# Two half norms, biases folded later, first scores let in earlier, longer warming, in the first stage of a one-core layer

### What does this kernel compute?

```python
def _layernorm(x, axis=-1, eps=1e-05):
    m = jnp.mean(x, axis=axis, keepdims=True)
    v = jnp.var(x, axis=axis, keepdims=True)
    return (x - m) / jnp.sqrt(v + eps)
...
    # first half of the layer: L0
    q = x @ Wq.T + bq
    k = x @ Wk.T + bk
    v = x @ Wv.T + bv
    a = q @ k.T * scale + spatial_encoding + edge_encoding
    attn = jax.nn.softmax(a, axis=-1)
    return attn @ v
...
    # second half: L1, 4 heads, local_pattern = long_range_pattern = adj
    sig = jax.nn.sigmoid(f1[:, :, None] + f2[:, None, :])
    local_att = _masked_softmax(local_pattern[None] * sig, lmask)
    Xa = jnp.einsum('hij,hjd->hid', att, Xw)
    ...                      # batch norm, MLP, att again, ELU, MLP
...
    h = jnp.maximum(_layernorm(x, axis=-1), 0.0)
    x = x + _L0_gnn_ref(h, adj, adj, Wq, bq, Wk, bk, Wv, bv)
    h = jnp.maximum(_layernorm(x, axis=-1), 0.0)
    x = x + _L1_gnn_ref(h, adj, adj, ...)
```

### What does the change do?

The first 512 rows of x come in two transfers of 256 rows, each with a semaphore, and their statistics, power and normalisation are done as two halves of two tiles. The folding of the biases on TensorE moves from ahead of the first products to behind the fourth (its results now go to bank 6), and with it ScalarE's copies of them and the waits on these. The warming transposes before the weights are 22 where they were 14; the 8 and the 6 further on are gone. ScalarE normalises chunk 1 behind its second v copy, VectorE's statistics of chunks 1 to 3 stand at other places in its order (chunk 3's behind product 9, ahead of the ReLU rests of chunk 2). TensorE's first scores wait for the first 22 splits, and the second tile's for all 24. A semaphore of a later stage is replaced with one that exists, with no other change there.

```diff
@@ -394,8 +394,15 @@
         def _(sp):
 
             for g in range(NCH):
-                sp.dma_start(x_sb[:, TPC * g:TPC * (g + 1)],
-                             x[g * CH:(g + 1) * CH, :].rearrange("(t p) d -> p t d", p=P)).then_inc(x_in[g], 16)
+                if g == 0:
+
+                    for half, landed in ((0, x_in[0]), (1, x_more)):
+                        sp.dma_start(x_sb[:, 2 * half:2 * half + 2],
+                                     x[2 * half * P:2 * (half + 1) * P, :].rearrange("(t p) d -> p t d", p=P)
+                                     ).then_inc(landed, 16)
+                else:
+                    sp.dma_start(x_sb[:, TPC * g:TPC * (g + 1)],
+                                 x[g * CH:(g + 1) * CH, :].rearrange("(t p) d -> p t d", p=P)).then_inc(x_in[g], 16)
                 if g == 0:
                     for n, (w, landed) in enumerate(((wqT, wq_in), (wkT, wk_in))):
                         sp.dma_start(wqkv[:, n], w.rearrange("(c p) d -> p c d", p=P)).then_inc(landed, 16)
@@ -511,10 +518,14 @@
             pool.affine_select(out=ident[:], in_=ident[:], compare_op=ALU.not_equal, fill=1.0,
                                base=0, pattern=[[-1, P]], channel_multiplier=1).then_inc(const_ready, 1)
 
-            for g in range(NCH):
-                gs = slice(TPC * g, TPC * (g + 1))
-                pool.wait_ge(ln1_veps, g + 1)
-                pool.tensor_tensor(rstd1[:, gs], veps[:, gs], neg_half[:, gs], ALU.pow).then_inc(ln1_rstd, 1)
+            def row_rstd(n, ts):
+                pool.wait_ge(ln1_veps, n + 1)
+                pool.tensor_tensor(rstd1[:, ts], veps[:, ts], neg_half[:, ts], ALU.pow).then_inc(ln1_rstd, 1)
+
+            row_rstd(0, slice(0, 2))
+            row_rstd(1, slice(2, TPC))
+            for g in range(1, NCH):
+                row_rstd(g + 1, slice(TPC * g, TPC * (g + 1)))
 
             def copy_q(k, b):
                 pool.tensor_copy(qcur[:, b], qhl[:, :, tile_cols(k)]).then_inc(qcur_ready, 1)
@@ -650,13 +661,17 @@
             act.wait_ge(wqk_done, 1)
             act.activation(wqk_hl[:, 0:KC], bank[7].rearrange("p (c d) -> p c d", c=KC), ACT.Copy, scale=1.0 / 32
                            ).then_inc(wqk_headed, 1)
-            act.wait_ge(shift_done, 1)
-            act.activation(qbias[:], bank[3][:, 0:KC], ACT.Copy, scale=1.0 / 32).then_inc(qbias_ready, 1)
-            act.activation(qk_const[:], bank[3][:, KC:KC + 1], ACT.Copy, scale=1.0 / 16).then_inc(qk_const_ready, 1)
-            normalise_head(1)
-            act.wait_ge(qbias_ready, 1)
             for m in range(NP * NCH):
+                if m == TPC:
+                    act.wait_ge(qbias_ready, 1)
                 proj_head(m)
+                if m == 1:
+                    normalise_head(1)
+                if m == TPC - 1:
+                    act.wait_ge(shift_done, 1)
+                    act.activation(qbias[:], bank[6][:, KC:2 * KC], ACT.Copy, scale=1.0 / 32).then_inc(qbias_ready, 1)
+                    act.activation(qk_const[:], bank[6][:, 2 * KC:2 * KC + 1], ACT.Copy, scale=1.0 / 16
+                                   ).then_inc(qk_const_ready, 1)
                 if m % NP == TPC - 1 and m // NP + 1 < NCH:
                     relu_head(m // NP + 1)
                 if m % NP == NP - 1 and m // NP + 2 < NCH:
@@ -934,23 +949,20 @@
             def fold_biases():
                 for e in range(KC):
                     for a in range(KC):
-                        pe.matmul(bank[3][:, e:e + 1], wk_nat[:, a, e * P:(e + 1) * P], vec[:, BQ, a:a + 1],
+                        pe.matmul(bank[6][:, KC + e:KC + e + 1], wk_nat[:, a, e * P:(e + 1) * P], vec[:, BQ, a:a + 1],
                                   start=(a == 0), stop=(a == KC - 1))
                 for a in range(KC):
-                    last = pe.matmul(bank[3][:, KC:KC + 1], vec[:, BK, a:a + 1].broadcast_to([P, P]),
+                    last = pe.matmul(bank[6][:, 2 * KC:2 * KC + 1], vec[:, BK, a:a + 1].broadcast_to([P, P]),
                                      vec[:, BQ, a:a + 1], start=(a == 0), stop=(a == KC - 1))
                 last.then_inc(shift_done, 1)
 
             pe.wait_ge(const_ready, 3)
-            keep_warm(14, bank[7])
+            keep_warm(22, bank[7])
             transpose_weight(0, wq_in)
             transpose_weight(1, wk_in)
             fold_key_bias()
-            keep_warm(8, bank[2])
             transpose_h(0)
             fold_weights()
-            fold_biases()
-            keep_warm(6, bank[2])
             pe.wait_ge(w_split, 1)
             pe.wait_ge(wc_split, 1)
             for m in range(NP * NCH):
@@ -958,10 +970,10 @@
                 dst = bank[PROJ_BANKS[m % 6]]
                 if m % NP == 0:
                     pe.wait_ge(hT_split, KC * (g + 1))
-                if m == 3:
+                if m == TPC:
+
                     pe.wait_ge(qbias_ready, 1)
                     pe.wait_ge(qk_const_ready, 1)
-                if m == TPC:
                     pe.wait_ge(wqk_split, 1)
                 if m == 2 * NP:
                     pe.wait_ge(heads_in, 16 * 3 * H)
@@ -979,10 +991,13 @@
                             h, w = khl[:, KC * a + c, j * P:(j + 1) * P], wv_hl[:, KC * z + c]
                             last = pe.matmul(dst[:, 0:D + 2], h, w, start=(n == c == 0), stop=(n == 2 and c == KC - 1))
                 last.then_inc(proj_done, 1)
+                if m == TPC - 1:
+                    fold_biases()
                 if m % NP == TPC - 1 and g + 1 < NCH:
                     transpose_h(g + 1)
 
-            pe.wait_ge(proj_split, NP * NCH)
+
+            pe.wait_ge(proj_split, NP * NCH - KC)
 
 
             def scores(k, b, chunks):
@@ -1067,6 +1082,7 @@
                     project_w(k - 2)
 
             tile_b(0, 0, attended=False, norm=False)
+            pe.wait_ge(proj_split, NP * NCH)
             tile_b(1, 1, norm=False)
             tile_b(2, 0)
             tile_b(3, 1)
@@ -1310,20 +1326,21 @@
         @block.vector
         def _(dve):
 
-            def row_stats(g):
-                gs = slice(TPC * g, TPC * (g + 1))
-                dve.wait_ge(x_in[g], 16)
-                for t in range(TPC * g, TPC * (g + 1)):
+            def row_stats(ts):
+                for t in ts:
                     dve.bn_stats(bnst[:, 0, t], x_sb[:, t]).then_inc(ln1_stats, 1)
-                for t in range(TPC * g, TPC * (g + 1)):
+
+            def row_veps1(ts):
+                for t in ts:
                     dve.wait_ge(ln1_stats, t + 1)
                     dve.bn_aggr(mv1[:, t], bnst[:, 0, t]).then_inc(ln1_mv, 1)
-                dve.wait_ge(ln1_mv, TPC * (g + 1))
-                dve.tensor_scalar(veps[:, gs], mv1[:, gs, 1], LN_EPS, None, ALU.add).then_inc(ln1_veps, 1)
-
-            def normalise_rows(g):
-                dve.wait_ge(ln1_rstd, g + 1)
-                for t in range(TPC * g, TPC * (g + 1)):
+                dve.wait_ge(ln1_mv, ts[-1] + 1)
+                cs = slice(ts[0], ts[-1] + 1)
+                dve.tensor_scalar(veps[:, cs], mv1[:, cs, 1], LN_EPS, None, ALU.add).then_inc(ln1_veps, 1)
+
+            def normalise_rows(n, ts):
+                dve.wait_ge(ln1_rstd, n + 1)
+                for t in ts:
                     dve.tensor_scalar(hn_all[:, t], x_sb[:, t], mv1[:, t, 0:1], rstd1[:, t:t + 1],
                                       ALU.subtract, ALU.mult).then_inc(hn_all_ready, 1)
 
@@ -1350,12 +1367,18 @@
 
             def normalise_bias(g):
                 gs = slice(TPC * g, TPC * (g + 1))
-                dve.wait_ge(ln1_rstd, g + 1)
+                dve.wait_ge(ln1_rstd, g + 2)
                 dve.scalar_tensor_tensor(nbias1[:, gs], mv1[:, gs, 0], -1.0, rstd1[:, gs], ALU.mult, ALU.mult
                                          ).then_inc(nbias_ready, 1)
 
-            row_stats(0)
-            normalise_rows(0)
+            dve.wait_ge(x_in[0], 16)
+            row_stats((0, 1))
+            row_veps1((0, 1))
+            dve.wait_ge(x_more, 16)
+            row_stats((2, 3))
+            row_veps1((2, 3))
+            normalise_rows(0, (0, 1))
+            normalise_rows(1, (2, 3))
             dve.wait_ge(w_headed, 1)
             dve.tensor_tensor(wv_hl[:, KC:2 * KC, 0:D], wqkv[:, 2], wv_hl[:, 0:KC, 0:D].bitcast(F32), ALU.subtract
                               ).then_inc(w_split, 1)
@@ -1363,22 +1386,29 @@
             dve.scalar_tensor_tensor(wv_hl[:, KC:2 * KC, D:D + 2], bank[6][:, 0:KC].unsqueeze(2).broadcast_to([P, KC, 2]),
                                      1.0 / 16, wv_hl[:, 0:KC, D:D + 2].bitcast(F32), ALU.mult, ALU.subtract
                                      ).then_inc(wc_split, 1)
+            dve.wait_ge(x_in[1], 16)
+            row_stats((4, 5))
             relu_rest(0)
-            row_stats(1)
+            row_stats((6, 7))
+            row_veps1(range(TPC, 2 * TPC))
             dve.wait_ge(wqk_headed, 1)
```

(22 more changed lines are left out.)

### Where does the old version spend its time?

One profiled execution on the slowest core, in us unless ns is written; L12 is line 12 of the kernel. 1 busy time (PEld: TensorE's weight loads), 2 busy tenths in 40 slices (PEclk: granted clock), 3 DMA queues, 4 the chain that ended last, 5 costly groups with the idle time before them and its releaser, 6 DMA issues.

```text
span 725.8 us, 17893 instructions
## 1 busy us (share of the span) xinstructions
PE 674.0 (93%) x7181; PEld 602.1 (83%) x7181; DVE 564.0 (78%) x952; ACT 435.5 (60%) x564; POOL 170.6 (24%) x187
## 2 busy tenths in 40 slices
PE   8999999999999957999899999899999999999995
PEld 7878888888888846888788888788887699999994
DVE  4869888888888869999999999999995934333335
ACT  4733433433434578999999999999994502211212
POOL 1610000000000044444544444544430000000000
PEclk9999999999999997999999999999999999999999
DMA  6106353353353674777777777778638099999993
GB/s 216 76 0 233 116 200 148 119 197 146 123 200 140 255 274 168 291 312 290 312 302 312 302 308 308 306 297 315 267 121 346 0 374 424 427 425 424 424 400 126
DMA packets 30436, 181.90 MB, mean 251 GB/s; under 512 B 3569, under 2 KB 9121, under 8 KB 9633
## 3 DMA queue, kind: packets, MB, share of 16 engines
q1 hardware_dynamic: 30368, 180.93, 63.8%
HBM read 101.20 MB, written 79.72 MB: 249 GB/s over the span
## 4 chain that ended last, share of the span: by engine, by line
PE 44%; issue 25%; ACT 21%; DVE 6%; DMA 2%; POOL 1%; SPq 0%; POOLq 0%; DVEq 0%; ACTq 0%
PE banks L994 11%; PE banks L1021 11%; ACT eb L770 10%; PE banks L1127 10%; ACT eb_more L770 5%; PE banks L1140 4%; PE banks L1003 3%; ACT att L778 2%; ACT eb L765 2%; DMA adjt<-adjm_dram 2%; PE banks L980 1%; ACT eb_more L765 1%; PE banks L1035 1%; PE banks L976 1%; DVE ob L1806 1%
## 5 line engine op out<-in xcount | busy, mean ns | idle before, releaser
L1140 PE MATMUL banks<-att,xw 128*64 128x128 f32 x1920 | 119.6, 278 | 0.0
L1140 PEld LDWEIGHTS banks<-att,xw 128*64 128x64 f32 x1920 | 105.1, 138 | 10.2 <-issue 10.0
L1127 PE MATMUL banks<-ident,eb 128*128 128x128 f32 x704 | 89.7, 282 | 23.6 <-ACT eb L770 16.4
L1127 PEld LDWEIGHTS banks<-ident,eb 128*128 128x128 f32 x704 | 78.6, 144 | 34.3 <-ACT eb L770 26.4
L1567 DVE COPY att<-banks 128x1536 f32<-128x1536 f32 x60 | 104.9, 1749 | 2.4 <-PE banks L1127 2.4
L1021 PE MATMUL banks<-vhl,att_hl 128*128 128x512 f32 (+1 forms) x512 | 102.1, 346 | 2.1 <-DVE att_hl L1417 1.6
L1264 PE MATMUL banks<-place,emb 128*64 128x128 f32 x1792 | 100.8, 273 | 1.0 <-DMA place<-att_dram 1.0
L1264 PEld LDWEIGHTS banks<-place,emb 128*64 128x64 f32 x1792 | 98.3, 137 | 1.5 <-DMA place<-att_dram 1.5
L1556 DVE CUSTOM_DVE_ANT_0 eb<-eb,adjt 128x2048 f32<-128x2048 f32 x41 | 99.4, 2425 | 0.0
L994 PE MATMUL banks<-khl,qcur 128*128 128x512 f32 x384 | 95.5, 398 | 1.6 <-DVE qhl L1343 1.6
L675 ACT ACTIVATE att_hl<-banks 128x512 fp32r<-128x512 f32 x64 | 38.2, 599 | 95.9 <-PE banks L1003 94.7
(11 more groups left out here) (177 smaller groups left out, 936.3 us busy)
## 6 DMA issues: line engine op xcount, KB each, us to landing
att_dram<-att SPq DMA_DIRECT2D x56, 1024.0 KB, 4.7
place<-att_dram SPq DMA_DIRECT2D x28, 2048.0 KB, 18.8
adjt<-in_adj SPq DMA_DIRECT2D x16, 1024.0 KB, 6.7
adjm_dram<-msk SPq DMA_DIRECT2D x16, 1024.0 KB, 4.8
adjt<-adjm_dram SPq DMA_DIRECT2D x16, 1024.0 KB, 7.3
f2b<-f_dram SPq DMA_DIRECT2D x1, 3072.0 KB, 9.9
x_sb<-in_x SPq DMA_DIRECT2D x4, 512.0 KB, 6.1
x_dram<-x_sb SPq DMA_DIRECT2D x1, 2048.0 KB, 7.2
```

What stands on the lines that cost most here:

```text
L1127: last = pe.transpose(bank[n][:, t * P:(t + 1) * P], slot(m, h)[:, j * P:(j + 1) * P], ident[:])
L1140: last = pe.matmul(bank[4 + KC * b + c][m * E:(m + 1) * E, 0:P], xw[:, j, h * E:(h + 1) * E], att_of(i)[:, h, j * P:(j + 1) * P], start=(j ...
```

### What were the times without the change?

| what | before |
|---|---|
| time, median of 3 runs | 726.0 us (725.57 to 727.08) |
| the profiled execution's own time | 727.57 us |
| span of the profiled execution | 725.8 us |
| granted TensorE clock, mean | 0.989 |
| busy: TensorE / VectorE / ScalarE / GpSimd | 93% / 78% / 60% / 24% |
| first stage: first 24 products end, first score begins | 42.03 us, 43.59 us |

### Did it help?

The kernel needs nearly the same time, 0.28% less.

| what | before | changed |
|---|---|---|
| time, median of 11 runs each | 727.08 us | 724.72 us (722.72 to 725.40) |
| ratio to the kernel before | | 0.9972, 95% interval 0.9960 to 0.9985 |
| span of the profiled execution | 725.8 us | 723.2 us |
| first v products of chunk 0 begin | 13.81 us | 12.05 us |
| q' products of chunk 0 begin | 18.06 us | 17.41 us |

The kernel is faster by 0.28%, 2.0 us of 727.08 (0.0028 x 727.08), with 1.1 to 2.9 us as the interval. The recorded ratio is not the quotient of the two medians, which is 0.9968 (2.4 us) and lies inside the interval.

What follows compares the result with a forecast made beforehand. TensorE was taken to set the pace in the first 44 us, with waits for VectorE's splits, and to stay busy behind them. 0.7 + 1.57 = 2.3 us off 726.0 gave 723.7, rounded to 723.8 us, range 722.5 to 725.7.

Steps and rivals of the forecast that it cites:

- The wait for the banks: At TensorE's first scores: they no longer wait for the last q' split, so 1.57 us of idle time go.
- VectorE free when the first scores end: At the first scores: banks 0 to 3 are split over 2 us earlier, and VectorE can take the scores at once.
- The folding leaves the path and returns behind the fourth product: Ahead of chunk 0's products: 1.95 us leave with six transposes, 1.24 us return; some 0.5 us remains at the q' products.
- The longer warming holds the weights back by about a microsecond: At the start on TensorE: the longer warming may hold back the weight transposes by about a microsecond.
- The idle 1.18 us ahead of chunk 1 go: TensorE ahead of chunk 1: ReLU rests are done before it asks, its idle 1.18 us goes, 1.7 us ahead by then.
- Chunk 3's statistics leave 0.7 us of the lead: Ahead of chunk 2's ReLU rests on VectorE: these end near 28.5 us, leaving about 0.7 us through the last product.
- the sum of the prediction: Whole kernel: 0.7 us of lead plus 1.57 us of the scores' wait, 2.3 us saved.
- The strongest counter-argument of the prediction: Start and chunk 2: 22 warming transposes cost 1.8 us, late statistics another 2 us; about 727.6 us; slower given 0.06.

### Why was the prediction right, and which of its terms were off?

The main cause of the measured outcome is that TensorE's first score begins 2.99 us earlier, at 40.60 us in place of 43.59. 1.57 us of that is the wait for the last two splits, which is gone; 1.25 us is the earlier end of the 24 products (42.02 and 40.77 us), from the new order of the work ahead of them; the last 0.17 us is that the scores begin while the products still run out. The measured gain was 2.0 us with an interval of 1.1 to 2.9, so the trace's 2.99 us lies just above it, and the span of the two profiled executions differs by 2.6 us. The lead was 3.1 us when VectorE began on the last of the scores (244.7 and 241.6 us) and 4.83 us at its last instruction; 2.2 us of it were lost behind that, where the last output transfers are issued and land, 5.4 us in place of 3.1. Both the growth and the loss lie where the program is unchanged, and their cause is open.

**The wait for the banks, predicted as 1.57 us: right, but for VectorE.** With only this wait changed in the kernel before, the scores began as the products ran out, with no idle time, and the ratio was 0.9970 (0.9955 to 0.9985). Put back in the changed kernel, the wait was there again with 1.56 us. It could go because the first scores write banks that hold v products. In the kernel before, the last of these was split by 40.16 us and the last q' product by 43.53 us, and the scores waited for both. The prediction also had VectorE free when the first scores end. It was not quite: in the changed kernel it was busy with the last q' split and the row shift until 42.63 us and took the first block of scores at 42.66 us, 2.06 us behind the first score, where in the kernel before it stood waiting and took it 1.79 us behind. By the second block it waited for TensorE again, so this cost nothing. Nothing close behind took the gain back: the first exponential began 3.12 us earlier (50.73 and 47.61 us), and the scores of a later tile 3.17 us earlier (103.12 and 99.95 us).

**The folding leaves the path and returns behind the fourth product, about 0.5 us left at the q' products: near in size (0.65 us), but not by its own terms.** The prediction took 1.95 us off the path ahead of the products (the folding and six warming transposes), put the folding's 1.24 us back behind the fourth product, and let the longer warming cost about 1 us. That gives -0.3 us (1.95 - 1.24 - 1) and not 0.5. What it left out is that the 8 warming transposes ahead of the rows' transposes go too, 1.21 us from their start to that of the rows' (8.08 and 9.29 us). The lead at that place also hangs on a chain that the prediction did not follow: VectorE's statistics of chunk 1, GpSimd's power, VectorE's bias, ScalarE's normalisation, TensorE's transposes. Two moves feed it. With the folding put back ahead of the products the q' products came 0.86 us later (0.75 us counted from the transposes of chunk 0), since ScalarE's normalisation stands behind its second v copy, and VectorE's bias behind its first v rest. With the statistics of chunk 1's first two tiles put back behind the ReLU rests of chunk 0, the way from the transposes of chunk 0 to the q' products took 0.63 us longer. The two are not to be added, as they meet in one chain. The prediction named only the first.

**The longer warming holds the weights back by about a microsecond: they were held back 1.43 us (5.44 to 6.87 us), and it cost nothing.** About 0.6 us of this is the later landing of the weights behind two transfers of x (6.00 us with 14 warming transposes, where TensorE waited for them), the rest the warming. The key bias follows the weights with the same short gap as before (0.25 us), and the 8 warming transposes that stood there before are gone, so TensorE comes to the rows' transposes at 9.22 us, before at 9.29. The half norms are likewise without effect: the rows are ready at 7.41 us, 1.8 us earlier than before, and wait for TensorE until 9.22 us. With the front put back whole (one transfer, one norm, 14 and 8 warming transposes) the first score was at 40.51 us and the ratio 0.9976 (0.9962 to 0.9991), as in the changed kernel. But the pieces of the front are not free to be parted. With 14 warming transposes and all else changed, the weights landed 0.64 us behind the end of the warming, TensorE's matmuls ran at the slow pace until about 14 us, the first score came 1.84 us later, and the ratio was 1.0003 (0.9987 to 1.0019). With the front put back, the 14 ended at 5.37 us and the weights' transposes began there. So 14 were enough with one transfer of x ahead of the weights, and with two they were not; the prediction did not see this, and it needed no number for it, since the change has both.

**The idle 1.18 us ahead of chunk 1 go: right.** VectorE does chunk 2's statistics from 14.24 us, mostly in time in which it stood idle before, and TensorE goes on to chunk 1 without a wait; the lead there was 1.99 us, predicted 1.7.

**Chunk 3's statistics leave 0.7 us of the lead: the mis-sized term.** The mechanism came as described, a new wait of TensorE of 0.78 us for the ReLU rests of chunk 2. But VectorE was done with these at 27.81 us, where the prediction put it near 28.5. Its own lengths (1.40, 0.5 and 1.27 us) leave 25.3 us for the end of the v rests ahead of the statistics, and these ended at 24.83 us. 1.32 us of lead were left (29.19 and 27.87 us), 0.6 us more than predicted: 0.3 us of this was there already ahead of chunk 1, and chunk 2 took 0.67 us (1.99 to 1.32) where the prediction has 1.0 (1.7 to 0.7).

So the sum of the prediction, 2.3 us, was 0.7 us under what the trace shows at the first score: 0.55 us is the lead at the last product, 1.25 us in place of 0.7, the rest is that the scores begin while the products still run out. That the sum came so near to the measured 2.0 us is in part luck. The time of one execution behind the first score scatters by more than this gap: in eight profiled executions of eight kernels it was 680.6 to 683.2 us, and the stretch behind VectorE's last instruction alone differed by 2.2 us between the kernel before and the changed one.

The strongest counter-argument of the prediction was that the longer warming pushes the weights back and that late statistics cost another 2 us, more than the scores' wait gives. The weights were pushed back and it did no harm; the late statistics cost 0.60 us (0.78 us of idle time in place of 0.18).

### What carries over to other kernels?

Let the first work of the next stage wait for the buffers that it overwrites, and not for a whole stage: that was 1.57 us for one relaxed wait and one added behind it. Before an early ready time is bought (here 1.8 us for the normalised rows), look at what the consumer does at that moment; TensorE was still busy with the weights. When a transfer is put ahead of another in a queue, the engine that waits for the second needs work for just as long: here TensorE, idle for 0.64 us, stayed at its slow pace for 8 us more.

### What did the runs show of the hardware?

Two of the eight profiles have a long stretch of TensorE at its slow pace near the start, and both have an idle time of over half a microsecond ahead of it. In one, with the scores' wait changed alone, the engine had been fast (the weights' transposes took a median of 273 ns, from 5.4 us on), was idle for 1.50 us, and then 8 products of 128x256 took 3.20 us and not 1.89. The granted clock read 0.50 from 10 to 14 us, the lower of the two levels, 1.2 of 2.4 GHz. In the other, with 14 warming transposes in the changed kernel, the engine had not yet been fast, was idle for 0.64 us, and a transpose of 128x128 took 421 ns and not 273 until about 14 us. In the other six profiles no idle time ahead of the first products was above about 0.3 us, and all were fast from about 7 us on. That the idle time is the cause fits all eight, but no run changes it alone.

In the kernel with 14 warming transposes the clock column read 1.00 throughout, while the matmuls were as long as at the lower level; so the length of a known matmul is the surer sign:

```profile
10.00:12.00 2.00, 2.00 (x9) 1.00 0.89 267
12.00:14.00 2.00, 2.00 (x6) 1.00 0.12 22
```

The Trainium skill, page "TensorE: Matmul & The Clock Gate", section "What's actually happening", has TensorE at 1.2 GHz by default and at 2.4 GHz once it has been busy; the trace agrees, as the first warming transposes of every kernel here took about 421 ns and transposes of the same shape further on 273. Its section "Seeing it yourself" warns that the recorded clock events on this chip were seen to be unreliable; the trace agrees, by the clock of 1.00 beside transposes of 421 ns, which all eight profiles also show for the first warming transposes.

The moment at which the fast pace began was not the same from one execution to the next: the same 22 warming transposes took 4.95, 4.95, 4.30 and 4.14 us in four kernels (in the first two all were slow, in the others the last were fast), and the rows' transposes began between 8.45 and 9.33 us accordingly. Of a change of half a microsecond at the start of a kernel, one profile of each version therefore says little.
